# GpSimd and VectorE exchange two operations in the first expert stage of a two-layer kernel

**Trace summary.** How to read it: one execution, slowest core, us unless ns; L and a number is a source line. 1 busy time by engine, 2 the same in 40 slices (tenths; PEclk the granted TensorE clock), 3 DMA queues, 4 the chain that set the end, 5 groups by cost and what they waited for, 6 DMA issues and landing times. The chain is left out here.

```text
span 1090.8 us, 15045 instructions
## 1 busy us (share of the span) xinstructions
PE 921.0 (84%) x4445; PEld 725.8 (67%) x4447; DVE 732.7 (67%) x1241; ACT 479.1 (44%) x847; POOL 387.8 (36%) x332
## 2 busy tenths in 40 slices
PE   1148768889999999997598789789899999999998
PEld 1137556667877778775377667567677777777676
DVE  5978988647777777775654177589857455545466
ACT  3424443248888788886233455354531000000121
POOL 4522110017877878776300000031600222222174
PEclk9968888899999999999599899979999999999999
DMA  6210100031222212220200021120402576764377
GB/s 215 85 39 0 39 1 0 1 112 54 107 75 84 106 53 106 79 80 21 86 1 0 29 78 39 34 85 1 154 29 101 190 250 226 243 243 131 108 233 230
DMA packets 37255, 102.16 MB, mean 94 GB/s; under 512 B 5136, under 2 KB 6160, under 8 KB 34640
## 3 DMA queue, kind: packets, MB, share of 16 engines
q1 hardware_dynamic: 22832, 66.76, 17.5%
q0 software_dynamic: 6320, 20.71, 6.5%
q10 hardware_dynamic: 8064, 14.21, 3.6%
HBM read 80.82 MB, written 20.84 MB: 93 GB/s over the span
## 5 line engine op out<-in xcount | busy, mean ns | idle before, releaser
L764 POOL TENSOR_TENSOR expert_hid<-expert_prod,expert_gates 128x512 f32<-128x512 f32 x128 | 212.8, 1668 | 65.8 <-DVE expert_prod L842 64.3
L842 DVE TENSOR_TENSOR expert_prod<-up,expert_relu 128x512 f32<-128x512 f32 x128 | 88.0, 688 | 72.7 <-ACT expert_relu L802 72.7
L1787 POOL DMA_INDIRECT route_rows<-xn_scratch,slot_token x47 | 44.7, 952 | 187.1 <-PE turn L2176 136.5
L797 ACT ACTIVATE expert_relu<-gate 128x512 f32<-128x512 f32 x128 | 76.5, 598 | 49.0 <-PE gate L61 48.3
L833 DVE TENSOR_TENSOR expert_hidp_lo<-expert_hid,expert_hidp_hi 128x512 fp32r<-128x512 f32 x128 | 96.1, 751 | 0.1
L1839 ACT ACTIVATE route_rows<-up 128x256 f32<-128x256 f32 x47 | 18.0, 384 | 169.9 <-PE up L2189 169.9
L2199 PE MATMUL row<-w_ring,route_rows 128*128 x188 | 88.3, 593 | 0.0
L790 ACT ACTIVATE expert_hidp_hi<-expert_hid 128x512 fp32r<-128x512 f32 x128 | 80.2, 626 | 3.9 <-POOL expert_hid L764 1.9
L802 ACT ACTIVATE expert_relu<-expert_relu 128x512 f32<-128x512 f32 x128 | 79.7, 623 | 0.1
L2025 DVE COPY route_rows<-row 128x512 f32<-128x512 f32 x47 | 32.5, 691 | 42.8 <-PE row L2199 42.8
L59 PE MATMUL gate<-latent_p_hi,expert_w_hi 128*128 128x512 f32 x128 | 52.3, 408 | 9.6 <-DVE expert_prod L842 6.5
(11 more groups left out here) (373 smaller groups left out, 2472.2 us busy)
## 6 DMA issues: line engine op xcount, KB each, us to landing
expert_gates<-gate_scratch SPq DMA_DIRECT2D x16, 1024.0 KB, 5.3
y_scratch<-route_rows ACTq DMA_DIRECT2D x47, 256.0 KB, 3.0
w_ring<-in_wrt_up SPq DMA_DIRECT2D x16, 512.0 KB, 3.9
w_ring<-in_wrt_down SPq DMA_DIRECT2D x16, 512.0 KB, 5.6
expert_raw<-in_experts SPq DMA_DIRECT2D x16, 384.0 KB, 3.0
x_rows<-in_x SPq DMA_DIRECT2D x4, 1024.0 KB, 5.4
ctx_t<-in_ctx_t SPq DMA_DIRECT2D x4, 1024.0 KB, 5.1
ctx_raw<-in_ctx_t SPq DMA_DIRECT2D x4, 1024.0 KB, 4.9
```

The costliest lines, as they stand in the source:

```text
L764: pool.tensor_tensor(hid[:, m % 4], prod[:, m % 2], gates[:, i, g * GW:(g + 1) * GW], ALU.mult).then_inc(hid_ready, 1)
L797: act.activation(relu[:, m % 2], gate_bank[m % 2][:, :], ACT.Relu).then_inc(relu_done, 1)
L842: dve.tensor_tensor(prod[:, m % 2], up_bank[m % 2][:, :], relu2[:, m % 2], ALU.mult).then_inc(prod_ready, 1)
L1787: pool.indirect_dma_start(rows[:, s % 2, :], None, kept.xn_dram, bass.IndirectOffsetOnAxis(slot_token[:, s:s + 1], 0)).then_inc(fetched[s ...
```

**Starting point.**

| what | value |
|---|---|
| time, median of 3 runs | 1091.59 us (1088.26 to 1092.58) |
| the profiled execution's own time, and its span | 1092.58 us, 1090.8 us |
| first and last `prod` multiply of the stage start at | 239.0 us, 507.96 us |
| busy in the whole span: PE, DVE, ACT, POOL | 84%, 67%, 44%, 36% |
| GpSimd's multiply by the gates, 128 times: shortest, median, longest | 1295, 1673, 1762 ns |
| VectorE's subtraction of the high part, 128 times: shortest, median, longest | 671, 681, 1770 ns |
| VectorE's subtraction of the weights, 16 times: shortest, median, longest | 959, 2052, 2054 ns |
| GpSimd's subtractions of the same shape (128x512 fp32r) elsewhere in the kernel, mean of four | 1296 to 1446 ns |

**Task.**

```python
xl = x2 @ Wdown.T
acc = jnp.zeros_like(xl)
for e in range(E):
    ye = xl @ rw1[e].T * _sqrelu(xl @ rwg[e].T) @ rw2[e].T
    acc = acc + w_dense[:, e:e + 1] * ye
out = shared + acc @ Wup.T
```

**Modification.** In this stage, VectorE multiplies by the gates right after its `prod` multiply, with a wait for its own result, and GpSimd takes the subtraction of the high part, two steps late as before. The waits move with the operations.

```diff
@@ -753,21 +753,23 @@
             pool.memset(zeros[:, :], 0.0).then_inc(zeros_set, 1)
             clear(pool, kept.finished)
 
+            def low(n, m):
+                pool.wait_ge(hid_hi, n + 1)
+                pool.tensor_tensor(hidp[1][:, m % 4], hid[:, m % 4], whole(hidp[0][:, m % 4]),
+                                   ALU.subtract).then_inc(hid_lo, 1)
+
             def pair_of_experts(e):
                 for m in range(2 * HALVES):
                     n = e * HALVES + m
-                    i, g = m // HALVES, m % HALVES // HJ
-                    if m % HALVES == 0:
-                        pool.wait_ge(gates_loaded[i], e * 8 + 16)
-                    pool.wait_ge(prod_ready, n + 1)
-                    wait_count(pool, hid_lo, n - 3)
-                    pool.tensor_tensor(hid[:, m % 4], prod[:, m % 2], gates[:, i, g * GW:(g + 1) * GW],
-                                       ALU.mult).then_inc(hid_ready, 1)
+                    if m >= SPLIT_LAG or not starts(e):
+                        low(n - SPLIT_LAG, m - SPLIT_LAG)
 
             pair_of_experts(0)
             with pool.Fori(1, E0 // 2) as pair:
                 e = 2 * pair
                 pair_of_experts(e)
+            for m in range(2 * HALVES - SPLIT_LAG, 2 * HALVES):
+                low((E0 - 2) * HALVES + m, m)
 
         @block.scalar
         def _(act):
@@ -828,21 +830,20 @@
                 dve.wait_ge(w_hi, e + 1)
                 dve.tensor_tensor(wp[i][1][:, :], raw[:, i], whole(wp[i][0][:, :]), ALU.subtract).then_inc(w_lo, 1)
 
-            def lo(n, m):
-                dve.wait_ge(hid_hi, n + 1)
-                dve.tensor_tensor(hidp[1][:, m % 4], hid[:, m % 4], whole(hidp[0][:, m % 4]),
-                                  ALU.subtract).then_inc(hid_lo, 1)
-
             def pair_of_experts(e, last=False):
                 for m in range(2 * HALVES):
                     n = e * HALVES + m
+                    i, g = m // HALVES, m % HALVES // HJ
                     dve.wait_ge(relu2_ready, n + 1)
                     dve.wait_ge(up_filled, n + 1)
-                    wait_count(dve, hid_ready, n - 1)
                     dve.tensor_tensor(prod[:, m % 2], up_bank[m % 2][:, :], relu2[:, m % 2],
                                       ALU.mult).then_inc(prod_ready, 1)
-                    if m >= SPLIT_LAG or not starts(e):
-                        lo(n - SPLIT_LAG, m - SPLIT_LAG)
+                    if m % HALVES == 0:
+                        dve.wait_ge(gates_loaded[i], e * 8 + 16)
+                    dve.wait_ge(prod_ready, n + 1)
+                    wait_count(dve, hid_lo, n - 3)
+                    dve.tensor_tensor(hid[:, m % 4], prod[:, m % 2], gates[:, i, g * GW:(g + 1) * GW],
+                                      ALU.mult).then_inc(hid_ready, 1)
                     if m % HALVES == DOWN_LAG + 1 and not (last and m > HALVES):
                         i = m // HALVES
                         low_weights(e + i + 1, (i + 1) % 2)
@@ -856,8 +857,6 @@
                 e = 2 * pair
                 pair_of_experts(e)
             pair_of_experts(E0 - 2, last=True)
-            for m in range(2 * HALVES - SPLIT_LAG, 2 * HALVES):
-                lo((E0 - 2) * HALVES + m, m)
 
         @block.tensor
         def _(pe):
```

**After the run.** New time over old: 0.9899, so faster.

The kernel after takes 1079.83 us (median of 4 runs, 1078.54 to 1080.76), the kernel before 1089.93 us (4 runs: the three of the table above and one more, 1088.26 to 1092.58). The ratio is 0.9899, with a 95% interval of 0.9872 to 0.9926: about 10 us less. The profiled execution of the kernel after took 1079.06 us, with a span of 1077.3 us.

A forecast was written before the change was run, and what follows sets the result against it. TensorE was taken to bound the stage, busy 48.80 of 50 us. Sixteen grown gaps add 2 to 5 us and the stage's end about 0.2, which from 1091.6 gives about 1094 us; range 1085 to 1102.

The forecast's parts named there:

- TensorE bounds the stage, and loses one gap per expert behind the weights' subtraction: Changed stage, kernel before: TensorE busy 48.80 of 50 us; next gate projection waits for `prod`, 6.5 us in all 16.
- VectorE's operations with two operands in SBUF and GpSimd's exclude each other, and `prod`, which reads PSUM, is not held: Changed stage: only one of GpSimd's operation and VectorE's SBUF-to-SBUF ones proceeds at a time; the weights' subtraction thus takes 2.05 us.
- The weights' subtraction still waits for GpSimd, so the gap behind it stays and grows by 0.1 to 0.3 us: Once per expert: TensorE's gap grows from 0.4 us by 0.1 to 0.3; sixteen times that is 2 to 5 us.
- the strongest way to the other side: Weights' subtraction gets its turn before GpSimd's next subtraction, takes 0.8 us not 2.05; gap closes, 6.5 us less, 1085 us.
- If the gap closes, 6.5 us are won, which gives 1085 us: TensorE's waits for `prod` behind the weights' subtraction, 6.5 us in all 16, vanish: 1085 us.
- VectorE's multiply, standing between two `prod`, delays the second `prod` behind the weights: After the weights' subtraction: multiply adds about 0.1 us, may wait for GpSimd's subtraction, and the next two `prod` are delayed.
- Plain steps keep TensorE's pace: Steps without the weights' subtraction: both engines need about 1.83 us of exclusive time, below TensorE's 2.04 us.

**Why the prediction was wrong.**

The forecast was 1094 us, 2.4 us slower than the 1091.6 us that it started from. The kernel took 1079.83 us, about 10 us less than the kernel before, which is below the range of 1085 to 1102.

- **TensorE bounds the stage, and loses one gap per expert behind the weights' subtraction: right.** With that subtraction left out the kernel before took 1081.34 us, against 1092.34 us for the kernel before beside it, which is as much as the change gained; the kernel after, with it left out too, took 1081.03 us.
- **VectorE's operations with two operands in SBUF and GpSimd's exclude each other, and `prod`, which reads PSUM, is not held: right.** With the weights' subtraction put between `prod` and the multiply by the gates, that multiply took 1.77 us in place of 0.69, as GpSimd's operation was ahead of it. `prod` took 674 to 693 ns in both kernels, 128 times each. The Trainium skill's page "SBUF — State Buffer", section "Who interferes with whom", has the same rule for a VectorE instruction with two inputs in SBUF and a GpSimd instruction that reads SBUF, and says that the order of issue decides who blocks. The traces agree: the weights' subtraction took 2052 ns where GpSimd was ahead and 952 where VectorE was.
- **The weights' subtraction still waits for GpSimd, so the gap behind it stays and grows by 0.1 to 0.3 us: wrong, and this step decided the sign.** The prediction let VectorE's multiply by the gates be held by a GpSimd subtraction, and its sum kept the old wait of the weights' subtraction without working out which of the two engines asks first at that place. In the trace the multiply starts 0.72 us after `prod` and takes its undisturbed 0.69 us; the weights' subtraction is issued 0.61 us behind it, 0.01 us ahead of GpSimd's next one. So it takes 0.95 us, and TensorE's waits for `prod` fall from 6.5 us in all to 0.2. The prediction named this case as the strongest way to the other side, and gave all outcomes faster by over 0.5% a chance of 0.17.
- **If the gap closes, 6.5 us are won, which gives 1085 us: mis-sized.** That was TensorE's idle time. By the starts of its matmuls an expert lost 0.70 us and not 0.40, and all of them 10.7 us. So even the case that came true was forecast too slow, and the range ended there. The undisturbed weights' subtraction was taken as 0.8 us, from the 0.81 that were left of it when GpSimd's record ended; it takes 0.95.
- **VectorE's multiply, standing between two `prod`, delays the second `prod` behind the weights: did not matter.** The multiplies behind the weights do wait (1.07 us in place of 0.69, twice per expert), but the next `prod` starts in time for TensorE, because the first is no longer late.
- **Plain steps keep TensorE's pace: right.** They take 2.04 us before and after.

The main cause, then: before, the weights' subtraction, once per expert, came while GpSimd was multiplying, waited for it and took 2.05 us in place of 0.95, which made the next `prod` about 1 us late and cost TensorE 0.70 us per expert, 10.7 us in all. In the new order VectorE is ahead of GpSimd at that place, and GpSimd waits, whose result nobody needs at once. That the order matters, and not only which engine has which operation, is shown by two kernels: the new assignment with the weights' subtraction put between `prod` and the multiply by the gates took 1092.32 us, as slow as the 1092.34 us of the kernel before beside it, and the old assignment with GpSimd made to wait for the weights took 1086.78 us, a gain of 4.8 us by the ratio of 0.9956. The new assignment adds the rest: in the old one GpSimd's late multiply keeps ScalarE waiting for 0.91 us, in the new one ScalarE reads nothing that GpSimd writes.

What is not shown is how firmly the order holds. It was the same in all 15 experts of the trace, mostly with 0.011 to 0.013 us between the two requests, and the four runs of the kernel after lie within 2.2 us of each other, so none of them lost the gain. But no run shifted the requests against each other by a little, so whether VectorE would also win a tie, or come second by 0.01 us and lose, stays open.

**What to carry to other kernels.**

Where VectorE and GpSimd exclude each other, add up what each has to wait for at the rare operation (here once per eight steps) as well as in the plain step, and put the order so that the engine waits whose result is needed last. Which of two requests comes first can be a matter of hundredths of a microsecond and decides the sign, so a forecast that hangs on it should give both outcomes real weight. Price a gap on TensorE by the distance between the starts of matmuls, not by the idle time beside it.

**What the runs showed of the hardware.**

- GpSimd's recorded length contains its wait for VectorE: the multiply by the gates (128x512) has a median of 1.673 us in the kernel before, where it begins 0.17 us behind VectorE's subtraction, and takes 1.29 us where it comes ahead of VectorE (in the kernel before with GpSimd made to wait for the weights, 15 times, 1286 to 1295 ns). Freed of the collision, GpSimd is no faster; its record is shorter.
- The exclusion has a fixed price in these traces. In the kernel before, GpSimd's multiply ends 1.15 us after the VectorE instruction that it began behind (median of 126; 1.29 us undisturbed), and VectorE's subtractions end after the GpSimd instruction that they began behind by 0.55 us (median of 23; 0.68 undisturbed) and, for the weights, by 0.82 us (median of 15; 0.95 undisturbed). So the one that comes second takes what is left of the first plus its own length, less about 0.14 us.
- After a gap the second fp32r matmul begins 0.34 us after the first one (388.90 and 389.24 in the kernel before), not 0.23, at an unchanged granted clock of 1.00. So a short stall costs more than its idle time. The rows suggest why: behind the gap the first matmul's weight load starts together with it, at 388.90, where the weight load of a matmul without a gap starts some 0.22 us ahead of it. No run here tests that alone.
